# A graph block on one core: key maxima three turns later, edge exponential and weighing moved in the key phase

### Which function is being tuned?

```python
xn = _layernorm(x)
x = x + gnn(xn, edges, ...) + mix(xn[None], ...)[0]
x = x + ffn(_layernorm(x)[None], ...)[0]
# gnn
e = jnp.exp(leaky_relu(a_src[src] + a_dst[dst]) - m[dst])
out = segment_sum(xh[src] * (e / denom[dst]), dst)
# mix, four times
h = _layernorm(x, ln1_g, ln1_b)
q = softmax(h @ Wq * scale, axis=-1); k = softmax(h @ Wk * scale, axis=-2); v = h @ Wv
x = x + einsum(q, einsum(k, v)) @ Wo + bo
x = x + gelu(_layernorm(x, ln2_g, ln2_b) @ W1 + b1) @ W2 + b2
```

### What was edited?

The maximum of a group's keys is taken three turns later on VectorE, and the key phase has three more turns, over which the windows of its four edge steps (now 14 half-turn slots each instead of 12 or 13) are laid. ScalarE's edge exponential stands one turn behind the logits' turn instead of two by its own count; as VectorE's turns now lag by three, that is two turns later against the maxima. The eight weighing parts are spread over the slots from the fifth behind the logits on, instead of from the first. Values, queries and feed keep their order.

```diff
--- before.py
+++ after.py
@@ -603,8 +603,9 @@
         edge_done, gap_ready, p_ready, carry_taken, rows_done = (k.sem(n) for n in ("edge_done", "gap_ready", "p_ready", "carry_taken", "rows_done"))
 
         PHASES = ("keys", "values", "queries", "feed")
-        TURNS = {"keys": NG, "values": NG, "queries": NG + 2, "feed": NG + 3}
-        AHEAD = {"keys": 2, "values": 0, "queries": 0, "feed": 1}
+        TURNS = {"keys": NG + 3, "values": NG, "queries": NG + 2, "feed": NG + 3}
+        AHEAD = {"keys": 1, "values": 0, "queries": 0, "feed": 1}
+        REST = {"keys": 5, "values": 1, "queries": 1, "feed": 1}
         SHARES = {"keys": 4, "values": 5, "queries": 3, "feed": 15}
         FIRST = {"queries": 4, "feed": NSTEP - (L - 1) * sum(SHARES.values()) - 4}
         HEAVY = STEP // 2
@@ -820,9 +821,9 @@
                         s = first_step(layer, phase) + q
                         if slot == a:
                             edge_logits(s)
-                        elif a < slot < b:
-                            n = b - a - 1
-                            for part in range(HEAVY * (slot - a - 1) // n, HEAVY * (slot - a) // n):
+                        elif a + REST[phase] <= slot < b:
+                            n, i = b - a - REST[phase], slot - a - REST[phase]
+                            for part in range(HEAVY * i // n, HEAVY * (i + 1) // n):
                                 edge_part(s, part)
                 return (lambda k: at(2 * k)), (lambda k: at(2 * k + 1))
 
@@ -848,7 +849,7 @@
                     dve.tensor_reduce(kmaxs[:, :, ds(g.i, 1)], kT_all[:, :, ds(g.i * T2, T2)], AX.X, ALU.max).then_inc(kmax_taken[g.b], 1)
 
 
-                written_out(l, NG, [(0, key_max)], *edges(l, "keys"))
+                written_out(l, NG, [(3, key_max)], *edges(l, "keys"))
                 for b in range(2):
                     dve.wait_ge(kmax_taken[b], seen((l + 1) * uses[b]))
                 chain.link(dve.tensor_reduce(kmax[:], kmaxs[:], AX.X, ALU.max))
```

### Where does the old version spend its time?

One profiled execution on the slowest core, in us unless ns is written; L12 is line 12 of the kernel. 1 busy time (PEld: TensorE's weight loads), 2 busy tenths in 40 slices (PEclk: granted clock), 3 DMA queues, 4 the chain that ended last, 5 costly groups with the idle time before them and its releaser, 6 DMA issues. The chain is left out here.

```text
span 4518.9 us, 53553 instructions
## 1 busy us (share of the span) xinstructions
PE 3146.6 (70%) x16064; PEld 2728.3 (60%) x16064; DVE 3102.3 (69%) x6454; ACT 1555.6 (34%) x3480; POOL 2434.7 (54%) x1881
## 2 busy tenths in 40 slices
PE   5593689965767997576799856769990044278890
PEld 4382578854656886465588745558880033178890
DVE  8434988877698877668888867798873436145557
ACT  3360145434324543441354344225440002122222
POOL 1457568876835888675388867538870700400006
PEclk8696999987899998789899978889995575589995
DMA  7443456666844666675465677636667340132214
GB/s 201 121 115 96 127 154 179 166 178 189 229 135 135 184 163 178 192 213 158 124 185 162 164 197 208 185 99 182 164 174 183 73 132 0 39 92 76 76 57 119
DMA packets 435399, 655.49 MB, mean 145 GB/s; under 512 B 217459, under 2 KB 362687, under 8 KB 421853
## 3 DMA queue, kind: packets, MB, share of 16 engines
q0 software_dynamic: 229152, 234.57, 21.2%
q10 hardware_dynamic: 67032, 251.55, 18.7%
q1 hardware_dynamic: 139065, 167.82, 13.6%
HBM read 354.06 MB, written 299.66 MB: 145 GB/s over the span
## 5 line engine op out<-in xcount | busy, mean ns | idle before, releaser
L720 POOL DMA_INDIRECT mix_got<-node_rows_dram,tok_ie x1600 | 2064.4, 1290 | 943.2 <-issue 478.0
L804 DVE SCALAR_TENSOR_TENSOR mix_got<-mix_got,mix_same_in 125x264 f32<-125x264 f32 x1500 | 748.4, 499 | 52.8
L1056 PE MATMUL mix_ps<-mix_w,mix_uT 128*125 128x256 f32 x3200 | 706.2, 379 | 0.0
L1066 PE MATMUL mix_ps<-mix_hT,mix_w 128*128 128x250 f32 x3200 | 703.8, 378 | 0.1
L1056 PEld LDWEIGHTS mix_ps<-mix_w,mix_uT 128*125 128x125 f32 x3200 | 600.3, 188 | 89.2
L1066 PEld LDWEIGHTS mix_ps<-mix_hT,mix_w 128*128 128x128 f32 x3200 | 607.4, 192 | 68.7 <-ACT mix_hT L1133 0.8
L788 DVE TENSOR_TENSOR mix_got<-mix_got 125x512 f32<-125x512 f32 x800 | 549.9, 687 | 109.6 <-ACT mix_got L1091 92.1
L1214 ACT ACTIVATE mix_uT<-mix_ps,mix_b 128x250 f32<-128x250 f32 x800 | 321.2, 472 | 211.5 <-PE mix_ps L1066 210.6
L1837 POOL DMA_INDIRECT coll_got<-ybuf_dram,held_slot x50 | 69.9, 1398 | 478.4 <-PEq L1814 463.5
L1133 ACT ACTIVATE mix_hT<-mix_ps,mix_ln 128x250 f32<-128x250 f32 x400 | 201.8, 559 | 291.9 <-PE mix_ps L951 212.1
L1121 ACT ACTIVATE mix_xhat<-tok_X,mix_shifts,mix_rstd 125x256 f32<-125x256 f32 x400 | 218.3, 602 | 218.5 <-DVE mix_shifts L832 126.2
(11 more groups left out here) (340 smaller groups left out, 5618.3 us busy)
## 6 DMA issues: line engine op xcount, KB each, us to landing
edge_out_dram<-mix_got ACTq DMA_DIRECT2D x100, 1904.0 KB
mix_hL<-hT_dram SPq DMA_DIRECT2D x200, 250.0 KB, 3.6
mix_got<-node_rows_dram,tok_ie POOLq DMA_INDIRECT x1600, 4.4
hT_dram<-mix_hT SPq DMA_DIRECT2D x100, 250.0 KB
edge_out_dram<-mix_got ACTq DMA_DIRECT2D x100, 221.0 KB
exp_w<-in_L_ffn_w_dram ACTq DMA_DIRECT2D x16, 1024.0 KB
mix_w<-in_L_mix_W_dram ACTq DMA_DIRECT2D x8, 1024.0 KB, 8.7
exp_tok<-buf_dram SPq DMA_DIRECT2D x32, 246.0 KB
```

The source lines that it names most:

```text
L720: pool.indirect_dma_start(got[:, b, c, 0:D + HEADS], None, dram["node_rows"], bass.IndirectOffsetOnAxis(ap=ie[:, e:e + 1], axis=0)).then_i ...
L804: edge.link(dve.scalar_tensor_tensor(out=got[:, b, c, 0:D + HEADS], in0=past, scalar=same_in[:, s % 2, c:c + 1], in1=got[:, b, c, 0:D + HE ...
L1056: last = pe.matmul(tok(ps[6 + g.b])[:, t, :], uT[:, g.b, f, t * P:(t + 1) * P], w2[:, f, :], start=(f == 0), stop=(f == FC - 1))
L1066: last = pe.matmul(feat(ps[2 + f // 2])[:, f % 2, :], w1[:, kc, f * 128:(f + 1) * 128], hT[:, g.b, kc, :], start=(kc == 0), stop=(kc == KC ...
```

### What were the times without the change?

| what | us |
|---|---|
| median of three runs (lowest, highest) | 4529.68 (4527.54, 4532.54) |
| the profiled execution, its time | 4520.63 |
| its span | 4518.9 |
| busy: TensorE, VectorE, ScalarE, GpSimd | 3146.6, 3102.3, 1555.6, 2434.7 |
| the key phase of layer 1, from about | 966 to 1098 |
| in it busy: TensorE, VectorE, ScalarE, GpSimd | 76.92, 84.37, 64.42, 87.42 |

### Did it help?

About level: a run takes 0.42% less time than it did.

| what | before | after |
|---|---|---|
| median, us (lowest, highest; five runs each) | 4528.61 (4526.06, 4532.54) | 4509.79 (4506.23, 4515.01) |
| ratio, 95% interval | | 0.9958 (0.9947 to 0.9968) |
| profiled execution, us (span) | 4520.63 (4518.9) | 4509.79 (4508.0) |
| key phases of layers 1, 2, 3, us | 131.7, 129.9, 130.6 | 121.6, 121.8, 122.0 |

What follows compares the result with a forecast made beforehand. VectorE's work behind the hT wait was taken to bound the key phases of layers 1 to 3; 2.95 us a cycle over four cycles in three layers gave 35 us, reduced to 22: 4508 us, between 4490 and 4526.

Steps and rivals of the forecast that it cites:

- The bound: Key phase, layers 1 to 3: hT copy waits behind the edge store; VectorE's 16.87 us after it end the 33.0 us cycle.
- The count of work behind the wait: Key-phase cycle: two maxima (0.59 us each) and one part (1.77 us) move ahead, leaving 13.9 us; cycle about 30.05 us.
- Later weighing alone brings nothing.: Key phase: starting the weighing parts later, without the lag of the maxima, gains no time.
- The size: Key phases of layers 1 to 3: 2.95 us a cycle, four cycles in three layers, 35 us, taken as 22 us.
- a first cycle that gains less: First key-phase cycle of each layer: smaller gain, as the exponential moves ahead of the first copies; no separate size.
- a longer hT wait: Key phase: a closer sequence of stores lengthens ScalarE's wait for the hT buffer somewhat; no separate size.
- the cycle that the prediction read: Layer 1 key phase, gap to gap from 1003.00 to 1036.00, 33.0 us, in the kernel before.
- The way to slower: Key phase: hT buffer met one turn earlier, seven parts behind the wait, cycle about 1 us longer; 4542 us, slower 0.09.

### Why was the prediction right?

The prediction was 4508 us, between 4490 and 4526; measured were 4509.8, with a ratio of 0.9958 (0.9947 to 0.9968). The mechanism was right. That the time came within 2 us is partly luck: the key phases gave more than was forecast, and the rest of the kernel took a part of it back.

**The bound.** It said that ScalarE's copy of hT waits for a buffer whose store is stuck behind the edge store, that VectorE's next maximum hangs on it, and that VectorE's work from there to the next logits ends the cycle. That is shown. With the key phase's edge stores cut to a sixteenth, its length fell from 130.7 to 105.8 us in the old order (means of three layers), and the whole change, worth 8.9 us a phase with whole stores, was worth 1.1 us. The DMA queues of the changed kernel show what the store does. ScalarE starts the edge store at 1004.71 us and SyncE the hT store at 1007.76; by their bytes q10 carries ScalarE's stores and q1 SyncE's. From 1006 to 1012 us, and q1 from 1012 to 1019 (packets, MB, and the time that the packets took as a share of the 16 DMA engines' time; these times are added up, so that it can pass 100%):

```profile
q10 hardware_dynamic: 301, 1.96, 106.3%
q0 software_dynamic: 66, 0.09, 4.0%
```

```profile
q1 hardware_dynamic: 280, 0.50, 19.8%
```

While the edge store takes the sixteen engines, q1 moves nothing: up to 1012 us it does not appear among the queues. Only then do the two hT stores started meanwhile go through (0.50 MB), and ScalarE's next copy of hT starts at 1018.84, 11.1 us after the start of the store that it waits for. The Trainium skill says in "DMA: Bandwidth & Descriptors", under "Issuing engines are not separate DMA queues", that transfers of all issuing engines end up on the same sixteen DMA engines and interleave there. This trace agrees on the shared engines, and GpSimd's gathers (q0) get 0.09 MB through beside the edge store; but the hT store does not come in between in the 4 us up to 1012. Why it stood is not shown.

**The count of work behind the wait.** It said that by the lag (the maxima taken three turns later) two maxima more and by the new slots one weighing part more (1.77 us) would stand ahead of the maximum that is held up, leaving 13.9 us instead of 16.87 behind it and cycles of 30.05 us. The changed kernel left 13.69 us behind it in the same cycle, and its cycles took 29.6 to 30.9 us. This is the main cause of the result: over the twelve cycles the stretch behind the held maximum fell from 15.9 to 13.8 us on the mean, 25 us in all, and the three key phases with edge work became 26.7 us shorter (392.2 to 365.5 us). Moving the border further confirms it from both sides. With the weighing begun at once in the changed kernel, four parts stand ahead and a phase takes 116.3 us; with the later weighing alone in the old kernel none stands ahead, or one, and a phase takes 143.1 us, 4565.8 us in all, ratio 1.0073 (1.0054 to 1.0092).

**"Later weighing alone brings nothing."** Too mild: alone it costs 0.73%, as just said, and beside the lag it takes back about half a per cent (ratios to the old kernel 0.9958 with it, 0.9907 without it). The other companion, the exponential one turn earlier by ScalarE's count, takes back somewhat more: with that put back alone the kernel took 4483.1 us, ratio 0.9894 (0.9874 to 0.9913). So each of the two works against the gain, which leaves the lag, with its longer windows, to carry it. That is an inference: the lag with both others undone was not tried.

**The size.** It multiplied the saving of one cycle, 2.95 us, by twelve, and took 13 from these 35 us, for a first cycle that gains less and for a longer hT wait. Neither reason holds. The first cycles gained 2.8 us each (means of three layers), as much as the second; and the held maximum started 16.6 us behind the gap where it had started 16.8 (means of twelve cycles), though in the cycle that the prediction read it was 16.8 instead of 16.1. What it had wrong is the step from one cycle to twelve: in the third and fourth cycle of each layer three parts stood ahead of the wait before the change too, so that there only one maximum moved across it. The third cycles gained 1.0 us, the fourth 2.3, of which 1.4 to 1.6 are a second wait of VectorE that is gone. That the deduction, with other reasons, came near (22 us forecast, 26.7 measured in the key phases) is luck.

The whole gained 18.8 us by the medians. In the profiled pair, where the whole differs by 10.9 us of span, 15.8 us are lost outside these key phases, 13 of them in the values and queries phases, and this is not explained. The queries phases are 10.6 us longer together; but they are about 13 us longer in the profile of the kernel with later weighing alone as well, which is slower, and about 2 us longer in that of the changed kernel with the exponential put back, which has the shortest of these key phases. So it is not shown to be something that the faster key phase sets off.

**The way to slower** (only one part ahead of the wait, 1 us more a cycle) did not happen: even in the first cycle three parts came ahead of the held maximum.

### What carries over to other kernels?

Where two engines wait for each other in turns, find the one wait in the cycle that neither of them can shorten, here a buffer behind a large store, and count what stands behind it in the written order of the engine that ends the cycle: here each piece moved ahead of it was worth about its own duration, and each moved behind it cost about as much. Count every cycle and not one: the one that the prediction read was the one with most to gain. A lag between producer and consumer is worth only as much as it moves work across that point, so its companions are best timed one at a time: here each of the two gave back about as much as the whole change gained, or more. And where the store that makes the wait can be moved, that can be worth more to the phase than the order (25 us a phase against 9 here), as long as the place it goes to has room; here it had none, and the whole time stayed where it was (ratio 1.0001).

### What did the runs show of the hardware?

Writing the fifteen rows in the feed phase, 8.2 MB a layer (4 steps x 15 rows x 125 partitions x 1088 bytes), was not free, though these phases are TensorE's (busy 357 of the 378 us from 1400 to 1778 us in the kernel before). The feed phases of layers 1 and 2 grew from 379.6 us to 407 and 413 us in the old order, and from 379.9 to 403 and 402 us in the new. ScalarE, which starts these transfers, was held up in the starting itself: in the kernel before with short stores two stores took 7.26 us to issue and three more 7.54 us, where two mostly take 0.78 us in the kernel before, and the next normalisation stood 15.84 us. From 1487 to 1497 us of that kernel with short stores the sixteen DMA engines were busy for a share of 0.97, and TensorE did nothing. That the loaded queue makes the issuing long is likely, but not tested. ScalarE's timeline there:

```profile
1482.29 7.26 ACTq L191 DMA_DIRECT2D edge_out_dram<-mix_got  x2
1489.58 7.54 ACTq L1092 DMA_DIRECT2D edge_out_dram<-tok_ie  x3
1497.17 1.09 ACT L1131 ACTIVATE mix_xhat<-tok_X,mix_shifts,mix_rstd 125x256 f32<-125x256 f32 x2 [15.84 <-issue]
```
